# Waits between groups of indirect DMAs in a four-layer graph network kernel

## What was changed

In the first sum, group 1 to 7 of the gathers each wait until the group ahead has landed. The scatters of the projection and of the last attention count on four semaphores in turn instead of one (`IN_FLIGHT` is 4), and before each fourth scatter, but the first, GpSimd waits until all scatters ahead have landed.

```diff
@@ sum_neighbours, gpsimd
                 if part == HELD - 1:
                     pool.wait_ge(turned, 3)
+                if 1 <= part < HELD:
+                    wait_gathered(pool, part - 1)
                 if part >= HELD:
                     pool.wait_ge(added, (part - HELD + 1) * PART)
@@ project_heads
-        v, ones, kept, stored = c.sem("v"), c.sem("ones"), c.sem("kept"), c.gather_sem("stored")
+        v, ones, kept, stored = c.sem("v"), c.sem("ones"), c.sem("kept"), c.lanes("stored")
...
+                if b % IN_FLIGHT == 0 and b:
+                    wait_landed(pool, stored, b)
                 pool.indirect_dma_start(rec_dram, bass.IndirectOffsetOnAxis(ap=K["order"][:, b:b + 1], axis=0),
-                                        rows[:, b, :], None).then_inc(stored, 16)
-            pool.wait_ge(stored, 16 * NB)
+                                        rows[:, b, :], None).then_inc(stored[b % IN_FLIGHT], 16)
+            wait_landed(pool, stored, NB)
@@ attend_last, sync
                 if n == BACK:
-                    sp.wait_ge(scattered, 16 * NB)
+                    wait_landed(sp, scattered, NB)
@@ attend_last, gpsimd
             for b in range(NB):
+                if b % IN_FLIGHT == 0 and b:
+                    wait_landed(pool, scattered, b)
                 pool.indirect_dma_start(back_dram, bass.IndirectOffsetOnAxis(ap=K["order"][:, b:b + 1], axis=0),
-                                        both[:, b, :], None).then_inc(scattered, 16)
+                                        both[:, b, :], None).then_inc(scattered[b % IN_FLIGHT], 16)
```

More of the change, by code:

```diff
@@ L2370, in attend_last @@
         wide_bank = [c.ps(f"wide{k}") for k in range(2)]
-        returned, joined, fetched, scattered, node = c.sem("returned"), c.sem("joined"), c.sem("fetched"), c.gather_sem("scattered"), c.sem("node")
+        returned, joined, fetched, scattered, node = c.sem("returned"), c.sem("joined"), c.sem("fetched"), c.lanes("scattered"), c.sem("node")
         counted = [c.sem(f"counted{k}") for k in range(RING)]
```

## What the kernel has to compute

```python
h = jnp.maximum(_layernorm(x, axis=-1), 0.0)
x = x + _L0_gnn_ref(h, edge_index, L0_gnn_W, L0_gnn_a)
...
# layer 0, for each of 4 heads
logits = s_src[src] + s_dst[dst]
e = jnp.exp(jax.nn.leaky_relu(logits, ALPHA))
rowsum = jax.ops.segment_sum(e, src, num_segments=N)
agg = jax.ops.segment_sum(e[:, None] * h[dst], src, num_segments=N)
h_prime = agg / rowsum[:, None]
...
# layer 2: 8 heads of this, then one more on their outputs
h = x @ W
s_src = h @ a[:f]
s_dst = h @ a[f:]
score = s_src[src] + s_dst[dst]
edge_e = jnp.exp(-jax.nn.leaky_relu(score, ALPHA))
rowsum = jax.ops.segment_sum(edge_e, src, num_segments=n_nodes)
msg = jax.ops.segment_sum(edge_e[:, None] * h[dst], src, num_segments=n_nodes)
```

## Where the time went without the edit

| what | value |
|---|---|
| time, median of 3 runs | 4804.62 us (4779.74 to 4816.3) |
| time of the profiled execution | 4784.84 us |
| its span | 4783.1 us |
| GpSimd busy | 2009.7 us (42%) |
| VectorE busy | 2838.0 us (59%) |
| gathers of the first sum, line 1623 | 416, 457.4 us busy, 1100 ns mean, 155.4 us idle before them |
| adds of the first sum, line 1697 | 416, 290.9 us busy, 699 ns mean |
| scatters of the projection, line 1948 | 25, from 3125.4 to 3159.9 us |
| scatters of the attention, line 2402 | 25, from 3920.8 to 3954.8 us |

### Its profile

The page is one execution under the profiler, slowest core; times in us unless marked ns, Lnnn a source line. Parts: engine busy times, 40 slices in busy tenths (PEclk is TensorE's granted clock), DMA queues, the critical chain, the costliest instruction groups (busy, mean ns, idle before and its releaser), DMA issues. The chain is left out here.

```text
span 4783.1 us, 47275 instructions
## 1 busy us (share of the span) xinstructions
PE 1666.0 (35%) x10711; PEld 941.5 (20%) x10711; DVE 2838.0 (59%) x4778; ACT 1638.3 (34%) x4317; POOL 2009.7 (42%) x1847
## 2 busy tenths in 40 slices
PE   3162111100000000001776433132222158899989
PEld 2041111000000000000221111021111148544444
DVE  5837499831477778896454433637878766521131
ACT  1331211100356567501666433224444455111010
POOL 0055666555777760003555555156777540000000
PEclk6586555555555555555566666565555589999999
DMA  3000000002666660000222222157788635768746
GB/s 127 14 19 1 3 1 1 1 1 93 179 186 182 187 161 0 0 0 26 45 62 71 71 61 63 25 175 239 248 263 255 188 104 147 281 232 278 270 163 205
DMA packets 215387, 553.44 MB, mean 116 GB/s; under 512 B 46177, under 2 KB 112411, under 8 KB 214404
## 3 DMA queue, kind: packets, MB, share of 16 engines
q0 software_dynamic: 99984, 272.83, 20.7%
q1 hardware_dynamic: 115188, 278.18, 17.1%
HBM read 485.70 MB, written 65.20 MB: 115 GB/s over the span
## 5 line engine op out<-in xcount | busy, mean ns | idle before, releaser
L912 POOL DMA_INDIRECT table<-edges_record,edges_place x391 | 485.6, 1242 | 293.2 <-DMA table<-edges_record,edges_place 183.2
L2707 PE MATMUL fourth_bank<-fourth_tile,fourth_z 128*128 128x512 f16 (+1 forms) x2800 | 560.0, 361 | 19.7 <-DVEq L2868 10.1
L1187 POOL DMA_INDIRECT blend_got<-rec,blend_slot x416 | 401.1, 964 | 368.1 <-DMA blend_got<-rec,blend_slot 254.3
L2069 POOL DMA_INDIRECT heads_got<-rec,heads_slot x416 | 472.0, 1135 | 160.8 <-issue 125.0
L1623 POOL DMA_INDIRECT sum_got<-rec,sum_slot x416 | 457.4, 1100 | 155.4 <-issue 122.3
L247 PE MATMUL blend_count<-blend_mov,blend_stat 128*128 x980 | 356.8, 461 | 335.1 <-DVE blend_mov L1239 223.2
L1697 DVE TENSOR_TENSOR rounds_y<-rounds_y,sum_got 128x516 f32 x416 | 290.9, 699 | 124.0 <-DVE rounds_y L1697 32.5
L203 PE MATMUL edges_p_key<-kept_ident,edges_key_row 128*128 128x128 f32 x4 | 1.1, 427 | 1034.5 <-DVEq L170 1034.5
L1239 DVE TENSOR_SCALAR blend_mov<-built_iota_low,built_low 128x800 f16 x490 | 217.5, 445 | 196.0 <-issue 100.3
L2707 PEld LDWEIGHTS fourth_bank<-fourth_tile,fourth_z 128*128 128x128 f16 x2800 | 261.6, 99 | 311.8 <-issue 15.2
L2182 DVE TENSOR_TENSOR third_a_y<-third_a_y,heads_got 128x520 f32 x416 | 287.6, 691 | 33.8 <-ACT heads_got L2220 17.3
(11 more groups left out here) (666 smaller groups left out, 4424.4 us busy)
## 6 DMA issues: line engine op xcount, KB each, us to landing
fourth_tile<-cs SPq DMA_DIRECT2D x100, 800.0 KB, 4.4
fourth_tile<-ct SPq DMA_DIRECT2D x100, 800.0 KB, 4.4
ct<-blend_cst SPq DMA_DIRECT2D x20, 1000.0 KB
heads_counts<-ct SPq DMA_DIRECT2D x25, 800.0 KB
cs<-heads_flipped SPq DMA_DIRECT2D x25, 800.0 KB
attend_cnt<-ct SPq DMA_DIRECT2D x50, 256.0 KB
sort_low_wide<-low SPq DMA_DIRECT2D x4, 3136.0 KB
attend_cnt<-ct SPq DMA_DIRECT2D x25, 288.0 KB
```

What stands on the lines that cost most here:

```text
L912: pool.indirect_dma_start(table, bass.IndirectOffsetOnAxis(ap=K["place"][0:lanes, t:t + 1], axis=0), K["record"][0:lanes, t, :], None).the ...
L1187: pool.indirect_dma_start(got[:, buf, r, :], None, rec_dram, bass.IndirectOffsetOnAxis(ap=slot[:, t:t + 1], axis=0)).then_inc(gathered[t % ...
L2069: pool.indirect_dma_start(got[:, buf, r, :], None, rec_dram, bass.IndirectOffsetOnAxis(ap=slot[:, t:t + 1], axis=0)).then_inc(gathered[buf ...
L2707: last = pe.matmul(bank[m][:, 0:w], z2[s % 2][:, k, part, :], tile[:, n % RING, at:at + w], start=(k == 0 and part == 0), stop=(k == NB - ...
```

## Timing with the edit

The kernel needs nearly the same time, 0.42% more.

The changed kernel takes 4819.77 us against 4798.36 us, medians of 34 runs each. The ratio is 1.0042 with a 95% interval of 1.0031 to 1.0053, or 15 to 25 us more. The profiled execution of the changed kernel has a span of 4819.4 us.

A forecast was written before the change was run, and what follows sets the result against it. GpSimd's new waits hold the next indirect DMAs and remove no work. First sum +8, projection +12 and attention 0 gave +20 us on 4804.62; with runs spreading by 0.7%, the likeliest time was put at 4818 us, range 4788 to 4845.

The forecast's parts named there:

- The first sum: Seven new GpSimd waits of 3.0 us, 21 us; VectorE held in row 13 until the eighth group lands: +8 us.
- The projection: Scatters end this stage; six waits of 2 to 3 us, less some idle time that they fill: +12 us.
- The attention: Six waits add about 16 us, just fitting before SyncE turns to the scatters' result: 0 us, give or take 6.
- The strongest way to the other side: First exponentials and attention units at full pace with a drained queue, taking 15 us from the attention: about 4795 us.
- the first term: First sum: the +8 us from gather groups landing later, which hold up VectorE and the first exponentials.

## Review

### Why the prediction was right

**The total.** I forecast 20 us more for the sum of the terms and 4818 us as the likeliest time. Measured were 0.42% more (0.31 to 0.53%), 20 us of 4798, and a time of 4819.8 us. That the time fits to 2 us is luck in part: the three runs that I started from have a median 6 us above that of the 34, and I had taken 7 us off the sum. The main cause is that in two stages GpSimd's chain of indirect DMAs sets when the next work can begin, and each wait for a group to land makes that chain longer. With the six waits of the projection alone the kernel took 0.18% more (0.01 to 0.34%), and the stage 65.7 us instead of 55.9. With the seven waits of the first sum alone it took 0.29% more (0.13 to 0.46%). With those of the attention alone it took 0.01% more (-0.16 to 0.18%). The three add up to 0.48%. In the trace of the changed kernel the three stages are longer than the means without the waits by 6.3, 9.5 and 0 us, 16 us in all; the few us that are left to the measured 15 to 25 can't be put to a stage.

**The first sum, forecast +8 us.** The size was right where it was argued: VectorE needs the scores of the eighth group of gathers for the factors of the next set, in row 13 of the first set, and read them 105 us after the first gather instead of 97. GpSimd's seven waits took 20.3 us over plain issues (their idle times add up to 22.4 us, less 7 x 0.30), where I had put 21. One reason that I gave was wrong: the first exponentials would be 7 to 9 us late as well, since their four groups land later. They began 7.3 us later but ended 9 us earlier, because their steps took 0.33 us instead of 1.40. It changed nothing, since VectorE then stood at row 13 until the eighth group landed. The whole stage came out at 6.3 us more in the changed kernel (682.5 us against a mean of 676.2) and 15.9 us more with the waits of the first sum alone. The difference is slow steps in the second set of that run (54.4 us instead of 44.3), which the forecast didn't have. With only the first three of the seven waits the eighth group was read after 94.3 us, earlier than with none, which shows that its landing is what counts and not the number of waits.

**The projection, forecast +12 us.** The mechanism was right: the next block begins when the last scatter has landed. The size is 10 us (65.4 and 65.7 us against a mean of 55.9). A wait leaves GpSimd idle for 2.54 us where a plain issue has 0.30, which is 2.24 us each and 13.4 us for six; idle time that GpSimd had before, while it waited for the rows that VectorE and ScalarE make, took the rest. With twelve waits instead of six the stage took 79.5 us, 13.8 more for six more, 2.3 us each. The Trainium skill, page "DMA: Bandwidth & Descriptors", section "Anatomy of one DMA — SWDGE (gpsimd) path", gives a DMA issued from GpSimd a fixed cost of some 2.0 us that is mostly the wait for the write to be confirmed, plus its bytes; for the 270 KB of one scatter (128 rows of 528 floats) an estimate by its fit is 2.6 us. The traces agree in size, with 2.54 us of idle time behind the issue of the last scatter of a group; counted from the start of that issue (0.97 us) it is 3.5 us.

**The attention, forecast 0 give or take 6.** The sum was right, and the way to it was not. I put the six waits at 16 us, which would just fit before SyncE takes the result back. The waits were sized well, 17.0 us over plain issues. But the last scatter came 58.8 us after the first instead of 34.0, 25 us later: the issues themselves took 8 us more, many of them 1.7 us instead of 1.0, which I had not counted and no run explains. And SyncE arrived sooner: it had issued the load of unit 28 by 44.3 us after the first scatter instead of 55.4, because the units ran evenly at 2.0 us each, without the gaps of 3 to 4 us. It then waited, and the table loads behind it came late: VectorE stood for 19.65 us where it had stood for 4.30. Gain and loss cancel. With the same waits and the result taken back 12 units later, VectorE stood for 5.5 us, and the kernel took 0.23% less than before (0.06 to 0.40%), about 11 us. TensorE's granted clock doesn't make the gaps: from 14 to 40 us after the first scatter it was 1.00 (2.4 GHz) in the kernel before, gaps and all, and in the three traces with the waits. In three of the other four traces without them it was 0.61 to 0.74, a mean between 1.2 and 2.4 GHz, so there it may add to the slow pace.

**The strongest way to the other side.** It was that a drained queue lets VectorE run at full pace, hides the first term and takes 15 us from the attention, for about 4795 us. The pace is real in both places, and its size in the attention was about right: with the waits VectorE began unit 28 some 15 us earlier (54.5, 52.4 and 54.8 us after the first scatter, against a mean of 68.8). Both times the time won ran into a wait for the DMAs that the change itself had delayed, so nothing of it reached the end.

### What to carry to other kernels

A wait until a group of indirect DMAs has landed costs the time until the landing, less the pause of a plain issue (2.2 us each in the projection here, 2.9 us in the first sum), wherever the chain of issues sets the end of a stage; where a consumer first touches a late group can be read from the trace before anything is built. Waits between groups can also make the other engines faster, as they did here, but the gain is only kept if what waits for the last DMA is moved back too. Stages that a change doesn't touch moved by up to 9 us between two traces here, so a stage is best compared over several traces.

### What the runs showed of the hardware

While GpSimd issued indirect DMAs for a long stretch without a wait, other engines fell into steps of 1.40 us that no row names a cause for. VectorE's instructions in the first exponentials are busy for 0.29 us, and started 1.40 us apart before and 0.33 us apart with a wait ahead of each group. ScalarE's activations of 0.40 us also started 1.40 us apart in such stretches, though in the kernel before it first ran 22 of them in 6.55 us. In the kernel before the slow steps began 50 us after the first gather; with three waits they began 34 us after the last wait, with the seven waits of the first sum alone 51 us after it.

They ended each time in a pause of GpSimd, a few us after it had issued its last gather. Timeline of ScalarE in the kernel before, and the view by stretches of 1256 to 1259 and 1259 to 1263 us (busy time and instructions of TensorE, its weight loads, VectorE, ScalarE and GpSimd, then TensorE's granted clock, the DMA engines' mean busy share and GB/s):

```profile
1259.67 0.40 ACT L1714 ACTIVATE sum_got<-sum_got,edges_place 128x129 f32<-128x129 f32 x1 [1.00 <-issue]
1261.07 0.40 ACT L1714 ACTIVATE sum_got<-sum_got,edges_place 128x129 f32<-128x129 f32 x1 [1.00 <-issue]
```
```profile
1256.00:1259.00 3.00, 0.00 (x0) 0.00 (x0) 0.38 (x1) 0.80 (x2) 0.03 (x1) 0.50 0.48 151
1259.00:1263.00 4.00, 0.00 (x0) 0.00 (x0) 0.70 (x1) 1.21 (x3) 0.00 (x0) 0.50 0.00 0
```

GpSimd had issued its last gather by 1256.03 and the DMA engines moved nothing from 1259 on, yet ScalarE kept its slow step for some 4 us more. A later stretch of the first sum (1302 to 1442 us), with 0.69 gathers per us against 0.80 and two pauses of 0.75 us in it, doesn't show slow steps. What slows the engines wasn't shown: a long queue of gathers goes with it, but in the kernel before the steps outlast the queue, and no run measured its depth by itself.
